# Condition products of tiles 1 to 7 as pairs on the two halves of TensorE's array, in 64 by 64 blocks, into two PSUM banks in turn

## The chip, the cores and the metric

One core of one Trainium2 chip runs the whole program. The metric is the device time of one execution in microseconds. The kernel before takes 431.17 us, the median of 3 runs (430.44 to 432.62).

## The reference, cut to what matters

`x` has 128 samples of 32 channels by 256 values. Each sample picks a 32 by 32 matrix by its index (the condition), and the products of sample and matrix feed a linear attention, an adapted projection and a gated feed-forward layer whose hidden values are kept two of four. The part that the change touches is the first line of the first function.

```python
def _L0_cond_ref(x, conditions, weights):
    w = weights[conditions]                      # 128 matrices of 32 x 32
    return jnp.einsum('bct,bcd->bdt', x, w)

def _L0_attn_ref(x, W_qkv, W_out):
    qkv = x @ W_qkv.T
    q, k, v = jnp.split(qkv, 3, axis=-1)         # then to 16 heads
    q, k = phi(q), phi(k)
    kv_cumsum, k_cumsum = jnp.cumsum(k * v, axis=2), jnp.cumsum(k, axis=2)
    out = q * kv_cumsum / (q * k_cumsum + EPS)
    return out @ W_out.T * HD ** (-0.5)

x = x + _L0_attn_ref(_L0_cond_ref(x, itok_B_1_198, L0_cond_weights), ...)
x = x + _L0_ffn_ref(_L0_cond2_ref(x, ...), ...)
```

## The kernel before, in words

The 4096 rows of `x` (sample and channel) are cut into 8 tiles of 512. A tile goes through these stages, each by a function of that name on TensorE, and helpers with the stage's name on ScalarE and VectorE:

- `cond` (L414): the condition products. The 512 rows of a tile are 4 groups of 128 rows, 4 samples each. `bdiag` holds for each group a 128 by 128 matrix with the four samples' 32 by 32 matrices on its diagonal and zeros elsewhere. For each half `h` of the 256 values and each group `g`, one float32 matmul has 128 columns of `x` as the stationary operand (the first of the two after the output) and the group's `bdiag` as the moving one, and writes 128 by 128 values into bank `cond{h}`. That is 8 matmuls to a tile; the last of each bank reports it (`cond_made`).
- `cond_hi` (L761, ScalarE) copies each bank, rounded to fp32r, to SBUF; `cond_lo` (L1181, VectorE) subtracts the copy from the banks, which leaves the rest. `cond_freed` then lets the projections start. All products but the condition's are made this way, as three fp32r products of high and low parts (`split_product`, L398 to L404).
- `project` (q, k, v), then the attention on VectorE, `out_proj`, `lora_in` and `adapted` (the adapted projection), `gate_up` (8 blocks), the choice of two of four on VectorE, and `down`.

The order of the work is written out by hand, engine by engine. In the steady state a step `i` (L645 on TensorE) opens with the condition products of tile `i + 2`, then does `gate_up(i, 0)` and the first projection `k0` of tile `i + 2`, and goes on mixing the stages of three tiles. The condition products of tiles 0 to 2 lie in `head` (L698), those of tiles 3 to 5 in `step_1` to `step_3`, those of tiles 6 and 7 in `step(4)` and `step(5)`.

What waits for the condition products besides: SyncE loads `bdiag` of the next tile when those of this tile are done (`load_bdiag`, L311), and the row tile that they read likewise (`load_xrow`, L306). A matmul waits for its bank: for tiles 1 and 2 until the tile before has left it, for later ones until the adapted projection of the tile two before has left it:

```python
for h in range(KH):
    if not is_first(t):
        pe.wait_ge(*(freed(t - 1, f"cond{h}") if t <= NEXT else freed(t - 2, f"ada{h}")))
    for g in range(GRP):
        last = nc.tensor.matmul(front_bank(t, f"cond{h}")[:, P * g:P * (g + 1)],
                                rows(t)[:, g, P * h:P * (h + 1)], bdiag[:, g, :], start=True, stop=True)
    last.then_inc(cond_made, 1)
```

Sizes: P = 128, NT = 512, KH = 2, GRP = 4, C = 32. `AHEAD` is tile 1 and `NEXT` tile 2; these two keep their high and low parts in `sparse` (L167) instead of `xc_hi` and `xc_lo`.

Of the kernel before, what the change touches and what calls it, by code (L numbers as in the profile page):

```python
# [13 lines left out]
P = 128  # L14
# [3 lines left out]
def adaln_attn_ffn(  # L18
# [30 lines left out]
    NT = 512  # L49
    TILES = ROWS // NT  # L50
    KH = T // P
    GRP = NT // P
# [20 lines left out]
    def table(t):  # L73
        return {0: BANK_FIRST, AHEAD: BANK_AHEAD, NEXT: BANK_NEXT}.get(t, BANK)
# [3 lines left out]
    def is_first(t):  # L78
        return t == 0

    def halves(h):
        return slice(0, KH) if h is None else slice(h, h + 1)

    def through(h):
        return KH if h is None else h + 1

    def count(h):
        return KH if h is None else 1

    AHEAD, NEXT = 1, 2  # L90
    CUT = 2
    WIN = 0.375

    def columns(c):
        return slice(0, NT) if c is None else slice(NT // CUT * c, NT // CUT * (c + 1))

    ctx = ExitStack()
    with ctx:
        def sb(name, shape, dt=F32):
            return ctx.enter_context(nc.sbuf_tensor(name, shape, dt))  # L100
# [4 lines left out]
        def sem(name):  # L105
            return ctx.enter_context(nc.semaphore(name))
# [31 lines left out]
        at = 0  # L138
# [12 lines left out]
        bdiag = sb("bdiag", [P, GRP, P])  # L151
# [15 lines left out]
        def cond_split(t):  # L167
            if t in (AHEAD, NEXT):
                own = slice(KH * (t - AHEAD), KH * (t - AHEAD + 1))
                return sparse[:, 0, own], sparse[:, 1, own]  # L170
            return xc_hi, xc_lo
# [29 lines left out]
        def rows(t):  # L201
            return xrow_ahead if t == AHEAD else xrow[:]
# [6 lines left out]
        def front_bank(t, name):  # L209
            n = table(t)[name]  # L210
            return all_ps[n // 2][:, n % 2]

        def front_banks(t, *names):
            a, b = table(t)[names[0]], table(t)[names[-1]]
            assert a // 2 == b // 2 and b - a == len(names) - 1
            return all_ps[a // 2][:, a % 2:b % 2 + 1]
# [18 lines left out]
        cond_made, phi_in_made, v_made, out_made, xa_made, ada_made = (  # L235
            sem(f"{n}_made") for n in ("cond", "phi_in", "v", "out", "xa_product", "ada"))
# [4 lines left out]
        xc_hi_made, at_hi_made, x1_hi_made, xa_hi_made, h2_hi_made = (  # L241
            sem(f"{n}_hi_made") for n in ("xc", "at", "x1", "xa", "h2"))
# [36 lines left out]
        def made(t, name):  # L279
            if name in PHI:  # L280
                return phi_in_made, 4 * t + PHI.index(name) + 1
            if name == "xa":
                return xa_made, t + 1
            return {"cond": cond_made, "v": v_made, "out": out_made, "ada": ada_made}[name[:-1]], KH * t + int(name[-1]) + 1

        def freed(t, name):
            if name in PHI:
                return phi_parts, 4 * t + PHI.index(name) + 1
            if name == "xa":
                return xa_freed, t + 1  # L290
            return {"cond": cond_freed, "v": v_freed, "out": x1_made, "ada": ada_freed}[name[:-1]], KH * t + int(name[-1]) + 1

        def rows_in(t):
            return (xrow_ahead_in, 16) if t == AHEAD else (xrow_in, 16 * (t if t > AHEAD else t + 1))
# [5 lines left out]
        def _(sp):  # L300
# [15 lines left out]
            def load_xcol(t):  # L316
                if not is_first(t):
                    sp.wait_ge(*freed(t - 1, "out1"))
                sp.dma_start(xcol[:], xcol_v[t]).then_inc(xcol_in, 16)
# [32 lines left out]
            for i in range(1, TILES - 1):  # L352
# [4 lines left out]
                load_xcol(i + 1)  # L357
            for c in range(CUT):
                sp.wait_ge(y_made, KH * (TILES - 1 + c + 1))
                sp.dma_start(y_v[TILES - 1][:, :, columns(c)], y[:, :, columns(c)]).then_inc(last_stored, 16)  # L360
            sp.wait_ge(last_stored, 16 * CUT)
            sp.wait_ge(y_stored, 16 * (TILES - 1))
# [34 lines left out]
        def _(pe):  # L397
# [16 lines left out]
            def cond(t):  # L414

                pe.wait_ge(*rows_in(t))
                if is_first(t):
                    pe.wait_ge(first_bdiag_made, BPG)
                else:
                    pe.wait_ge(bdiag_in, 16 * BPG * t)  # L420
                for h in range(KH):
                    if not is_first(t):

                        pe.wait_ge(*(freed(t - 1, f"cond{h}") if t <= NEXT else freed(t - 2, f"ada{h}")))
                    for g in range(GRP):
                        last = nc.tensor.matmul(front_bank(t, f"cond{h}")[:, P * g:P * (g + 1)],  # L426
                                                rows(t)[:, g, P * h:P * (h + 1)], bdiag[:, g, :], start=True, stop=True)
                    last.then_inc(cond_made, 1)


            BANK_BEFORE = {"k0": "cond0", "q0": "cond1", "k1": "k0", "q1": "q0", "v0": "k1", "v1": "q1"}
# [4 lines left out]
            def project(t, name):  # L436

                col = T * "qkv".index(name[0]) + P * int(name[1])
                if is_first(t):
                    if name == "k0":  # L440
                        pe.wait_ge(w_ready, QKV_SPLIT)
                elif t == AHEAD:
                    pe.wait_ge(*freed(t - 1, BANK_BEFORE_AHEAD[name]))
                elif t == NEXT:
                    pe.wait_ge(*freed(*BANK_BEFORE_NEXT[name]))
                else:
                    pe.wait_ge(*freed(t, BANK_BEFORE[name]))

                for k in range(KH):
                    if name == "k0":  # L450
                        pe.wait_ge(*freed(t, f"cond{k}"))
                    hi, lo = cond_split(t)
                    last = split_product(front_bank(t, name), [
                        (qkv_hi[:, k, col:col + P], qkv_lo[:, k, col:col + P], hi[:, k], lo[:, k])],
                        start=k == 0, stop=k == KH - 1)
                last.then_inc(made(t, name)[0], 1)

            def out_proj(t):
                if is_first(t):
                    pe.wait_ge(w_ready, OUT_SPLIT)  # L460
                for k in range(KH):
                    pe.wait_ge(at_ready, KH * t + k + 1)
                    for h in range(KH):
                        if k == 0 and t == 0:
                            pe.wait_ge(*freed(NEXT, f"cond{h}"))
                        elif k == 0 and t == TILES - 1:
                            pe.wait_ge(*freed(t - 1, f"ada{h}"))
                        elif k == 0:
                            pe.wait_ge(*freed(t + 1, f"v{h}"))
                        last = split_product(front_bank(t, f"out{h}"), [  # L470
                            (wo_hi[:, k, P * h:P * (h + 1)], wo_lo[:, k, P * h:P * (h + 1)], xc_hi[:, k], xc_lo[:, k])],
                            start=k == 0, stop=k == KH - 1)
                        if k == KH - 1:
                            last.then_inc(out_made, 1)
# [273 lines left out]
        def _(act):  # L748
# [10 lines left out]
                nc.scalar.copy(hi, raw).then_inc(w_hi_ready, 1)  # L759

            def cond_hi(t):  # L761
                for h in range(KH):
                    act.wait_ge(*made(t, f"cond{h}"))
                    if t > NEXT and h == 0:
                        act.wait_ge(*made(t - 2, "ada1"))
                    nc.scalar.copy(cond_split(t)[0][:, h], front_bank(t, f"cond{h}")).then_inc(xc_hi_made, 1)

            def phi_terms(t, s):

# [93 lines left out]

            def step_1():
                cond_hi(3)
                silu_gate(1, 0)
                silu_gate(1, 1)
# [36 lines left out]
            def step_2():  # L904
                exp_ln_set()
                guess_inverse(3)
                cond_hi(4)
                silu_set()
                silu_gate(2, 0)
# [36 lines left out]
            def step_3():  # L946
                exp_ln_set()
                guess_inverse(4)
                cond_hi(5)
                silu_set()  # L950
                silu_gate(3, 0)
# [220 lines left out]
        def _(dve):  # L1172
            def f32(ap):
                return ap.bitcast(F32)
# [6 lines left out]
            def cond_lo(t, h=None):  # L1181
                part = halves(h)
                dve.wait_ge(xc_hi_made, KH * t + through(h))
                names = [f"cond{n}" for n in range(KH)][part]
                hi, lo = cond_split(t)
                nc.vector.tensor_tensor(lo[:, part], front_banks(t, *names), f32(hi[:, part]),
                                        ALU.subtract).then_inc(cond_freed, count(h))

            def phi_sum(t, s):
# [132 lines left out]
            def select_count(i, m, c=None):  # L1322
# [8 lines left out]
                dve.wait_ge(sel_step, base + 5)  # L1331
                nc.vector.tensor_scalar(wins[:, cols], wins[:, cols], WIN, None, ALU.mult).then_inc(sel_step, 1)

# [421 lines left out]
```

## Time and profile before

| | |
|---|---|
| median of 3 runs | 431.17 us (430.44 to 432.62) |
| the profiled execution's own time | 431.96 us |
| its span, first to last instruction | 429.9 us |
| TensorE busy | 418.3 us, 97% |
| VectorE busy | 393.9 us, 92% |
| ScalarE busy | 250.6 us, 58% |
| condition matmuls (L426) | 128 records, 275 ns each, first at 10.7 us, last at 296.2 us |

How to read it: all rows come from one profiled execution. PE is TensorE's matmuls, PEld its weight loads, which run beside them; DVE is VectorE, ACT ScalarE, and a Q behind an engine's name is its instruction queue (SPq is SyncE's). A matmul's row gives its start and its whole length, through to its results; the next one may start long before that length is over, so the pace of a stretch is read from the distance between starts. A row with "x16" merges 16 records of one kind that follow one another. What stands in brackets is the engine's idle time before the row, and the work that ended it. "issue" is idle time that no recorded work of an engine ended.

### The profile page before, as it was taken

The numbers are of one execution on the slowest core, as the hardware profiler recorded it, in microseconds if no ns is written. First come the engines' busy times: TensorE is split into PE (matmuls) and PEld (weight loads), VectorE is DVE, ScalarE is ACT, GpSimd is POOL, SyncE is SP. The second block draws the span as 40 slices with busy tenths as digits, with TensorE's granted clock in tenths as the row PEclk, the third lists the DMA queues.
The fourth block names the chain that finished last, engine by engine and source line by source line (L and its number), as shares of the span: only waits on it lengthen the run. The fifth ranks groups of instructions, "written<-read, shape, count | busy, mean of one in ns | idle before, by whom it ended". The sixth has DMA issues, their size and how long they took to land.

```text
span 429.9 us, 5265 instructions
## 1 busy us (share of the span) xinstructions
PE 418.3 (97%) x1910; PEld 342.9 (80%) x1910; DVE 393.9 (92%) x489; ACT 250.6 (58%) x375; POOL 15.0 (3%) x20
## 2 busy tenths in 40 slices
PE   8879999999999999999999999999999999999995
PEld 3667878888888888888888888888888888888875
DVE  1798999999999999999999998998999999978996
ACT  2667765557736695567634888267861846525441
POOL 6000000000010000100000100010000100100010
PEclk9999999999999999999999999999999999999999
DMA  4982200040003400215000340203002200200022
GB/s 140 305 307 86 69 0 0 2 132 22 1 0 51 133 19 2 31 19 153 0 2 1 53 149 0 76 24 50 0 1 99 37 12 2 38 12 0 0 26 74
DMA packets 18010, 22.88 MB, mean 53 GB/s; under 512 B 5393, under 2 KB 11089, under 8 KB 17985
## 3 DMA queue, kind: packets, MB, share of 16 engines
q1 hardware_dynamic: 15104, 17.44, 12.4%
q0 software_dynamic: 2176, 4.26, 6.6%
q10 hardware_dynamic: 704, 0.85, 0.7%
q8 instruction: 15, 0.25, 0.2%
q14 instruction: 11, 0.08, 0.1%
HBM read 14.23 MB, written 8.32 MB: 52 GB/s over the span
## 4 chain that ended last, share of the span: by engine, by line
PE 78%; DVE 5%; issue 1%; ACT 1%; DVEq 0%; ACTq 0%
PE front_ps L403 7%; PE front_ps L402 7%; PE front_ps L401 7%; PE up_ps L401 6%; PE up_ps L403 6%; PE up_ps L402 6%; PE gate_ps L401 6%; PE gate_ps L403 6%; PE gate_ps L402 6%; PE down_ps L401 6%; PE down_ps L403 6%; PE down_ps L402 6%; PE front_ps L426 2%; DVE hid L1347 1%; DVE hid L1298 1%
## 5 line engine op out<-in xcount | busy, mean ns | idle before, releaser
L831 ACT ACTIVATE silu<-gate_ps 128x512 f32<-128x512 f32 x64 | 37.7, 595 | 29.4 <-PE gate_ps L403 29.2
L401 PE MATMUL up_ps<-h_lo,up_hi 128*128 128x512 f32 x128 | 49.9, 390 | 0.6 <-DVE hid L1298 0.6
L401 PE MATMUL gate_ps<-h_lo,gate_hi 128*128 128x512 f32 x128 | 50.3, 393 | 0.0
L402 PE MATMUL gate_ps<-h_hi,gate_lo 128*128 128x512 f32 x128 | 49.8, 389 | 0.0
L403 PE MATMUL gate_ps<-h_hi,gate_hi 128*128 128x512 f32 x128 | 49.8, 389 | 0.0
L403 PE MATMUL up_ps<-h_hi,up_hi 128*128 128x512 f32 x128 | 49.8, 389 | 0.0
L402 PE MATMUL up_ps<-h_hi,up_lo 128*128 128x512 f32 x128 | 49.8, 389 | 0.0
L401 PE MATMUL down_ps<-sparse,wd_hi 128*128 128x512 f32 (+1 forms) x120 | 45.9, 382 | 0.4 <-DVE sparse L1355 0.4
L403 PE MATMUL down_ps<-sparse,wd_hi 128*128 128x512 f32 (+1 forms) x120 | 45.8, 382 | 0.0
L402 PE MATMUL down_ps<-sparse,wd_lo 128*128 128x512 f32 (+1 forms) x120 | 45.8, 382 | 0.0
L1298 DVE TENSOR_TENSOR hid<-silu,up_ps 128x512 f32<-128x512 f32 x64 | 42.8, 680 | 3.0 <-PE up_ps L403 2.4
L840 ACT ACTIVATE mag<-hid 128x512 f32<-128x512 f32 x64 | 38.7, 629 | 7.3 <-DVE hid L1298 7.1
L1347 DVE SCALAR_TENSOR_TENSOR hid<-phi_ahead,hid 128x512 f32<-128x512 bf16 (+1 forms) x68 | 40.3, 655 | 0.2
L855 ACT CAST sparse<-hid 128x1024 fp32r<-128x1024 f32 (+1 forms) x32 | 31.8, 995 | 12.8 <-DVE hid L1347 12.5
L1355 DVE TENSOR_TENSOR sparse<-hid,sparse 128x1024 fp32r<-128x1024 f32 (+1 forms) x32 | 36.6, 1155 | 2.0 <-ACT sparse L855 1.7
L401 PE MATMUL front_ps<-xc_lo,early 128*128 128x512 f32 x92 | 35.8, 389 | 0.0
L402 PE MATMUL front_ps<-xc_hi,early 128*128 128x512 f32 x92 | 35.8, 389 | 0.0
L403 PE MATMUL front_ps<-xc_hi,early 128*128 128x512 f32 x92 | 35.8, 389 | 0.0
L815 ACT CAST xc_hi<-x 128x512 fp32r<-128x512 f32 x16 | 9.5, 617 | 36.0 <-DVE x L1259 36.0
L401 PEld LDWEIGHTS up_ps<-h_lo,up_hi 128*128 128x128 f32 x128 | 24.0, 188 | 6.0 <-DVE hid L1298 1.0
L401 PEld LDWEIGHTS gate_ps<-h_lo,gate_hi 128*128 128x128 f32 x128 | 24.0, 188 | 5.2 <-DVE h_lo L1286 0.5
L402 PEld LDWEIGHTS up_ps<-h_hi,up_lo 128*128 128x128 f32 x128 | 24.0, 188 | 5.0
(188 smaller groups left out, 899.0 us busy)
## 6 DMA issues: line engine op xcount, KB each, us to landing
xcol<-in_x_cols SPq DMA_DIRECT2D x8, 512.0 KB, 5.3
xrow<-in_x_rows SPq DMA_DIRECT2D x7, 512.0 KB, 3.6
out_y<-x SPq DMA_DIRECT2D x7, 512.0 KB, 3.1
out_y<-y POOLq DMA_DIRECT2D x7, 512.0 KB, 6.2
hid<-in_w_gate SPq DMA_DIRECT2D x1, 1024.0 KB, 8.2
hid<-in_w_up SPq DMA_DIRECT2D x1, 1024.0 KB, 10.2
mag<-in_w_qkv ACTq DMA_DIRECT2D x1, 768.0 KB, 5.0
x<-in_x_rows SPq DMA_DIRECT2D x1, 512.0 KB, 5.3
```

The lines of the kernel that those rows point to most:

```text
L401: nc.tensor.matmul(ps, w_hi, v_lo, start=start and n == 0, stop=False)
L402: nc.tensor.matmul(ps, w_lo, v_hi, start=False, stop=False)
L403: last = nc.tensor.matmul(ps, w_hi, v_hi, start=False, stop=stop and n == len(terms) - 1)
L426: last = nc.tensor.matmul(front_bank(t, f"cond{h}")[:, P * g:P * (g + 1)], rows(t)[:, g, P * h:P * (h + 1)], bdiag[:, g, :], start=True, s ...
L815: nc.scalar.copy(x1_hi[:, h], x1[:, h]).then_inc(x1_hi_made, 1)
L831: nc.scalar.activation(silu[:, b % 2], gate_ps[:, b % 2], ACT.Silu).then_inc(silu_made, 1)
L840: nc.scalar.activation(mag[:, m, j], hid[:, m, j], ACT.Abs).then_inc(mag_made, 1)
L855: nc.scalar.copy(sparse_hi[:, pair, columns(c)], hid[:, m, pair, columns(c)]).then_inc(sparse_hi_made, 1)
L1298: nc.vector.tensor_tensor(hid[:, m, j], silu[:, b % 2], up_ps[:, b % 2], ALU.mult).then_inc(hid_made, 1)
L1347: nc.vector.scalar_tensor_tensor(hid[:, m, j, cols], rank, bound, hid[:, m, j, cols], op, ALU.mult).then_inc(sparse_made, 1)
L1355: nc.vector.tensor_tensor(sparse_lo[:, pair, cols], hid[:, m, pair, cols], f32(sparse_hi[:, pair, cols]), ALU.subtract).then_inc(sparse_re ...
```

## The change

The condition products of tiles 1 to 7 are cut in two along the contraction. A group's `bdiag` is zero outside its 32 by 32 blocks, so its upper 64 rows only meet the first 64 output columns, and the lower 64 rows the last 64. Each matmul of 128 rows by 128 columns becomes two of 64 rows by 64 columns, on partitions 0 to 63 and 64 to 127, which use the upper and the lower half of the array's rows (array tiles of 64 by 128). The upper halves' results go to bank `cond0` and the lower ones' to `cond1`, in turn, so a bank now holds pieces of both halves `h`: `by_rows` and `cond_ps` give the copies on ScalarE and the subtraction on VectorE the matching views, in pieces of 64 columns. Both banks are waited for ahead of the first matmul, and both are reported at the last one. Tile 0 stays as it was.

```diff
@@ -209,6 +210,13 @@
+        def cond_ps(t, names):
+            ps = front_banks(t, *names)
+            return ps if is_first(t) else ps.rearrange("p a (m d) -> p a m d", d=HALF)
+
+        def by_rows(v):
+            return v.rearrange("p h n -> p (h n)").rearrange("p (m a d) -> p a m d", a=ROW_TILES, d=HALF)
...
@@ -416,16 +424,25 @@
                 else:
                     pe.wait_ge(bdiag_in, 16 * BPG * t)
-                for h in range(KH):
-                    if not is_first(t):
-
+                    for h in range(KH):
                         pe.wait_ge(*(freed(t - 1, f"cond{h}") if t <= NEXT else freed(t - 2, f"ada{h}")))
-                    for g in range(GRP):
-                        last = nc.tensor.matmul(front_bank(t, f"cond{h}")[:, P * g:P * (g + 1)],
-                                                rows(t)[:, g, P * h:P * (h + 1)], bdiag[:, g, :], start=True, stop=True)
-                    last.then_inc(cond_made, 1)
+                    for h in range(KH):
+                        for g in range(GRP):
+                            for a in range(ROW_TILES):
+                                own = slice(HALF * a, HALF * (a + 1))
+                                at = NT // KH * h + HALF * g
+                                last = nc.tensor.matmul(front_bank(t, f"cond{a}")[:, at:at + HALF],
+                                                        rows(t)[own, g, P * h:P * (h + 1)], bdiag[own, g, own],
+                                                        start=True, stop=True)
+                    last.then_inc(cond_made, KH)
...
@@ -759,11 +776,13 @@
-                    nc.scalar.copy(cond_split(t)[0][:, h], front_bank(t, f"cond{h}")).then_inc(xc_hi_made, 1)
+                    hi = cond_split(t)[0]
+                    nc.scalar.copy(hi[:, n] if is_first(t) else by_rows(hi)[:, n],
+                                   cond_ps(t, [f"cond{n}"])[:, 0]).then_inc(xc_hi_made, 1)
...
@@ -1183,7 +1202,9 @@
-                nc.vector.tensor_tensor(lo[:, part], front_banks(t, *names), f32(hi[:, part]),
+                if not is_first(t):
+                    hi, lo = by_rows(hi), by_rows(lo)
+                nc.vector.tensor_tensor(lo[:, part], cond_ps(t, names), f32(hi[:, part]),
                                         ALU.subtract).then_inc(cond_freed, count(h))
```

(`ROW_TILES, HALF = 2, P // 2`.) Here is TensorE around the condition products of tile 7 in `step(5)`, between the end of `down(4, 0)` and the start of `gate_up(5, 0)`, before:

```order
L402 MATMUL down_ps<-sparse,wd_lo 128x512
L403 MATMUL down_ps<-sparse,wd_hi 128x512
L426 MATMUL front_ps<-bdiag,xrow 128x128 [waits ada_freed,bdiag_in,xrow_in]
L426 MATMUL front_ps<-bdiag,xrow 128x128 x3
L426 MATMUL front_ps<-bdiag,xrow 128x128 [waits ada_freed]
L426 MATMUL front_ps<-bdiag,xrow 128x128 x3
L401 MATMUL gate_ps<-h_lo,gate_hi 128x512 [waits silu_made,ada_freed]
```

The same place in the changed kernel:

```order
L410 MATMUL down_ps<-sparse,wd_lo 128x512
L411 MATMUL down_ps<-sparse,wd_hi 128x512
L442 MATMUL front_ps<-bdiag,xrow 128x64 [waits ada_freed,bdiag_in,xrow_in]
L442 MATMUL front_ps<-bdiag,xrow 128x64 x15
L409 MATMUL gate_ps<-h_lo,gate_hi 128x512 [waits silu_made,ada_freed]
```

Eight matmuls of 128 columns have become sixteen of 64, and the wait between the two banks has moved ahead of the first; nothing else on TensorE has moved.

On ScalarE in the head, from the split of the adapter's weight to the second copy of tile 0's attention (`xc_hi<-tops`), around the copies of tile 2's condition products, before:

```order
L759 CAST lb_hi<-mag 128x256 [waits wproj_in]
L766 CAST sparse<-front_ps 128x512 [waits cond_made] x2
L783 ACTIVATE mag<-gate_ps 128x512 [waits w_ready,phi_in_made]
L784 ACTIVATE phi_ahead<-gate_ps 128x512
L811 CAST xc_hi<-tops 128x512 [waits phi_in_made,at_made]
L759 CAST gate_hi<-hid 128x8x128 [waits gate_in]
L811 CAST xc_hi<-tops 128x512 [waits phi_in_made,at_made]
```

In the changed kernel:

```order
L776 CAST lb_hi<-mag 128x256 [waits wproj_in]
L784 CAST sparse<-front_ps 128x8x64 [waits cond_made] x2
L802 ACTIVATE mag<-gate_ps 128x512 [waits w_ready,phi_in_made]
L803 ACTIVATE phi_ahead<-gate_ps 128x512
L830 CAST xc_hi<-tops 128x512 [waits phi_in_made,at_made]
L776 CAST gate_hi<-hid 128x8x128 [waits gate_in]
L830 CAST xc_hi<-tops 128x512 [waits phi_in_made,at_made]
```

The order is the same; the two copies are now in 8 pieces of 64, and both wait for the last condition matmul.

## Rows read from the trace of the kernel before

**Rows 1.** The page: span, busy time of two engines, granted clock by slices
```profile
span 429.9 us, 5265 instructions
PE 418.3 (97%) x1910; PEld 342.9 (80%) x1910; DVE 393.9 (92%) x489; ACT 250.6 (58%) x375; POOL 15.0 (3%) x20
...
PEclk9999999999999999999999999999999999999999
```

**Rows 2.** The page: shares of the chain that ended last, by engine
```profile
PE 78%; DVE 5%; issue 1%; ACT 1%; DVEq 0%; ACTq 0%
```

**Rows 3.** The chain in order of time (start us, us, what)
```profile
294.73 1.78 PE front_ps L426 x16
...
396.94 0.24 PE up_ps L403
397.27 0.70 DVE hid L1298
```

**Rows 4.** Window of one step, from tile 7's condition products to the next step
```profile
core 0: us, PE busy (x) PEld busy (x) DVE busy (x) ACT busy (x) POOL busy (x), PEclk, DMA share, GB/s
294.57:345.30 50.73, 50.73 (x233) 42.33 (x232) 47.12 (x56) 33.32 (x48) 1.20 (x1) 1.00 0.14 32
```

**Rows 5.** Timeline of TensorE's matmuls from 294 us
```profile
start us, us, engine line op out<-in xcount [idle before <-releaser]
294.34 0.39 PE L403 MATMUL down_ps<-sparse,wd_hi 128*128 128x512 f32 x1
294.57 1.95 PE L426 MATMUL front_ps<-bdiag,xrow 128*128 128x128 f32 x16
296.27 0.48 PE L401 MATMUL gate_ps<-h_lo,gate_hi 128*128 128x512 f32 x1
296.58 0.40 PE L402 MATMUL gate_ps<-h_hi,gate_lo 128*128 128x512 f32 x1
296.81 0.39 PE L403 MATMUL gate_ps<-h_hi,gate_hi 128*128 128x512 f32 x1
...
299.08 0.39 PE L401 MATMUL front_ps<-xc_lo,early 128*128 128x512 f32 x1
```

**Rows 6.** Timeline of TensorE's weight loads in the same stretch
```profile
294.34 1.98 PEld L426 LDWEIGHTS front_ps<-bdiag,xrow 128*128 128x128 f32 x16
296.24 0.19 PEld L401 LDWEIGHTS gate_ps<-h_lo,gate_hi 128*128 128x128 f32 x1
```

**Rows 7.** Timeline of loads and matmuls at 13.3 us, behind an idle stretch
```profile
13.34 0.19 PEld L401 LDWEIGHTS gate_ps<-xc_lo,early 128*128 128x128 f32 x1 [0.76 <-issue]
13.37 0.47 PE L401 MATMUL gate_ps<-xc_lo,early 128*128 128x512 f32 x1 [0.60 <-DVE xc_lo L1186]
...
13.44 0.19 PEld L402 LDWEIGHTS gate_ps<-xc_hi,early 128*128 128x128 f32 x1
13.67 0.40 PE L402 MATMUL gate_ps<-xc_hi,early 128*128 128x512 f32 x1
```

**Rows 8.** Timeline of matmuls of 256 columns at the end
```profile
420.59 0.28 PE L402 MATMUL front_ps<-sparse,wd_lo 128*128 128x256 f32 x1
420.71 0.28 PE L403 MATMUL front_ps<-sparse,wd_hi 128*128 128x256 f32 x1
```

**Rows 9.** Groups by line and shape: busy us, mean ns, idle before
```profile
L426 PE MATMUL front_ps<-bdiag,xrow 128*128 128x128 f32 x112 | 13.8, 276 | 1.9 <-issue 1.5 <-DVE bdiag L1609 0.4
```

**Rows 10.** Timeline of ScalarE and VectorE behind tile 7's condition products
```profile
295.65 0.58 ACT L766 CAST xc_hi<-front_ps 128x512 fp32r<-128x512 f32 x1 [2.02 <-PE front_ps L426]
296.55 0.59 ACT L766 CAST xc_hi<-front_ps 128x512 fp32r<-128x512 f32 x1 [0.31 <-PE front_ps L426]
...
297.24 1.23 DVE L1186 TENSOR_TENSOR xc_lo<-front_ps,xc_hi 128x1024 fp32r<-128x1024 f32 x1 [1.77 <-ACT xc_hi L766]
```

**Rows 11.** Waits of SyncE: waited for, us in total, times, longest
```profile
SPq L312 <- PE front_ps L426: 4.0, 1, 4.0
```

**Rows 12.** Timeline of SyncE, TensorE, ScalarE and VectorE in the head
```profile
23.88 1.80 SPq L314 DMA_DIRECT2D bdiag<-w_sel  x4
...
30.35 2.02 PE L426 MATMUL front_ps<-bdiag,xrow 128*128 128x128 f32 x16 [1.47 <-issue]
...
32.41 0.59 ACT L766 CAST sparse<-front_ps 128x512 fp32r<-128x512 f32 x1 [0.31 <-PE front_ps L426]
...
35.99 0.69 DVE L1248 TENSOR_TENSOR xc_lo<-tops,xc_hi 128x512 fp32r<-128x512 f32 x1 [0.77 <-ACT xc_hi L811]
37.04 1.23 DVE L1199 SCALAR_TENSOR_TENSOR phi_ahead<-mag,phi_ahead 128x1024 f32<-128x1024 f32 x1 [0.36 <-ACT phi_ahead L784]
```

More of the change, by code:

```diff
@@ L91, in adaln_attn_ffn @@
     CUT = 2
+    ROW_TILES, HALF = 2, P // 2
     WIN = 0.375
@@ L418, in cond @@
                     pe.wait_ge(first_bdiag_made, BPG)
+                    for h in range(KH):
+                        for g in range(GRP):
+                            last = nc.tensor.matmul(front_bank(t, f"cond{h}")[:, P * g:P * (g + 1)],
+                                                    rows(t)[:, g, P * h:P * (h + 1)], bdiag[:, g, :],
+                                                    start=True, stop=True)
+                        last.then_inc(cond_made, 1)
                 else:
                     pe.wait_ge(bdiag_in, 16 * BPG * t)
-                for h in range(KH):
-                    if not is_first(t):
+                    for h in range(KH):
                         pe.wait_ge(*(freed(t - 1, f"cond{h}") if t <= NEXT else freed(t - 2, f"ada{h}")))
-                    for g in range(GRP):
-                        last = nc.tensor.matmul(front_bank(t, f"cond{h}")[:, P * g:P * (g + 1)],
-                                                rows(t)[:, g, P * h:P * (h + 1)], bdiag[:, g, :], start=True, stop=True)
-                    last.then_inc(cond_made, 1)
+                    for h in range(KH):
+                        for g in range(GRP):
+                            for a in range(ROW_TILES):
[3 more added lines that the diff above has]
+                                                        rows(t)[own, g, P * h:P * (h + 1)], bdiag[own, g, own],
+                                                        start=True, stop=True)
+                    last.then_inc(cond_made, KH)
             BANK_BEFORE = {"k0": "cond0", "q0": "cond1", "k1": "k0", "q1": "q0", "v0": "k1", "v1": "q1"}
@@ L761, in cond_hi @@
             def cond_hi(t):
-                for h in range(KH):
-                    act.wait_ge(*made(t, f"cond{h}"))
-                    if t > NEXT and h == 0:
+                for n in range(KH):
+                    act.wait_ge(*made(t, f"cond{n}"))
+                    if t > NEXT and n == 0:
                         act.wait_ge(*made(t - 2, "ada1"))
-                    nc.scalar.copy(cond_split(t)[0][:, h], front_bank(t, f"cond{h}")).then_inc(xc_hi_made, 1)
+                    hi = cond_split(t)[0]
+                    nc.scalar.copy(hi[:, n] if is_first(t) else by_rows(hi)[:, n],
+                                   cond_ps(t, [f"cond{n}"])[:, 0]).then_inc(xc_hi_made, 1)
             def phi_terms(t, s):
```

## The prediction

> **What bounds the kernel now.** I read the page first. TensorE is busy for 97% of the span [rows 1], at a granted clock of 1.00 (the 2.4 GHz level) in every slice, and carries 78% of the chain that ended last, VectorE 5% [rows 2]. The chain in order of time [rows 3] shows where: it runs along TensorE through the condition products and on until the last up projection at 396.94 us; behind that it goes to VectorE (hid, then the selection) until the end. So whatever TensorE gains or loses ahead of 396.94 moves the end by as much, if no wait swallows it. The window over one whole step [rows 4] says that hardly anything is left to swallow: TensorE 50.73 of 50.73 us busy, VectorE 47.12. TensorE waits for nobody there, and the others have a few microseconds of room.
>
> Then the condition products themselves. The order shows 8 matmuls to a tile, the trace 16 records, so each float32 matmul runs as two, each with a weight load of its own. In tile 7 they begin at 294.57, and the load behind the last matmul starts at 296.24 [rows 5, 6]: fifteen steps in 1.67 us, 0.111 us a step, and 16 x 0.111 = 1.78 us for the tile, which is also the chain's figure [rows 3]. Seven tiles change, so 12.5 us of the kernel are at stake, and half of it would be 6.2.
>
> **What sets the 0.111 us.** Two things take that long. The load: where TensorE had stood idle [rows 7], the first load starts at 13.34 and the next at 13.44, with no matmul under way; the second matmul follows 13.44 by 0.23, one full matmul, so the first began when its load was done. A load of 128 columns takes about 0.10 to 0.11 us. The matmul: with 256 columns, the starts lie 0.12 us apart [rows 8], with 512 columns 0.23 [rows 5]; a condition matmul of 128 float32 columns costs as much as 256 of those, some 0.11. Load and matmul run side by side and tie.
>
> **The change part by part.** *The array is halved.* A tile now has 16 matmuls in the program, so 32 loads and 32 matmuls in the trace. A matmul streams 64 columns in place of 128: about 0.056 us (half of 0.111, an estimate). A load still has 128 columns (the stationary operand is rows(t)[own, g, P*h:P*(h+1)]); only its partitions fall from 128 to 64. No row of the trace has a load of fewer partitions, or two loads at once, so I bound a tile from both sides. Best: a half's load is half as dear and both halves run side by side, 16 x 0.056 = 0.89 us, 0.89 less. Middle: a load costs what it cost, and the two halves load and multiply side by side, 16 loads in each at 0.111 = 1.78 us, no change. Worst: loads go one behind the other, 32 x 0.111 = 3.55 us, 1.78 more. I take the middle: nearest are the load after idle and the 16 steps [rows 6, 7], whose column count does not change, and the halves have partitions and a PSUM bank of their own.
>
> The Trainium skill bears on this twice. "TensorE: Matmul & The Clock Gate", section LDWEIGHTS, says that a load's time goes by its columns and not by the rows of the contraction, and gives 128 columns / 1.2 GHz, 107 ns; by it the best case falls away and the sum lies between middle and worst. The load after idle [rows 7] agrees on the 0.10 to 0.11; that fewer partitions don't help, no run here shows.
>
> *Changing the division of the array.* If TensorE has to run empty before the halves and again behind them, a matmul's tail is exposed at each end. A 512-column matmul lasts 0.39 us with starts 0.23 apart [rows 5], a condition matmul 0.276 with 0.111 [rows 6, 9]: tails of 0.16 us each. Bounds: 0 (no emptying), and 0.16 plus a load of 0.11 that can't run ahead, at both ends, 0.54 us a tile. I take the tails alone, 0.32 us: they are measured, while the load may still run ahead.
>
> "TensorEngine Tiling (Array Packing)", section Key Properties, in the Trainium skill states that changing the tiling mode drains TensorE, and that different tiles may load and multiply in parallel; by it the drain is certain and the sum is the one taken here.
>
> *Both banks are reported at the last matmul.* Before, ScalarE copied bank 0 while bank 1 was made: 295.65, then 296.55 [rows 10]. Now both copies start behind the last matmul, so the second ends 0.58 us later, and so does VectorE's subtraction (297.24 to 298.47 becomes about 299.05, counted from the end of the products). The projection that waits for it starts at 299.08 [rows 5]: 0.61 us of room, just enough. VectorE waited 1.77 us there, so its queue loses a wait, not work. Price in the steps: 0 (bounds: 0, and some 0.1 a tile where the pieces of 64 columns read slower). In the head there is less room. The bdiag load of tile 2 is issued at 23.88, once tile 1's products are done (SyncE waited 4.0 us for them [rows 11]), and tile 2's products wait for it until 30.35 [rows 12]; so a longer tile 1 counts in full, through the DMA. For tile 2, ScalarE goes straight from its second copy (32.41) into work that VectorE stands waiting for, 0.77 us at 35.99 and 0.36 us at 37.04 [rows 12]: I count the 0.58 us in full (bounds 0 and 0.58).
>
> *Joint wait for both banks before the first matmul, and the copies in pieces of 64.* Nothing: the same number of copies of the same size, on engines with room [rows 4].
>
> **Sum.** 7 x (0 + 0.32) + 0.58 = 2.8 us. The profiled execution took 431.96 us (span 429.9 [rows 1]), so 434.8 by its clock; it stands 0.79 over the median of the three runs, 431.17, so I forecast **434.0 us**. Within this case the time lies between 431.2 (no emptying, the head's wait hidden) and 435.5 (7 x 0.54 + 0.58 = 4.4).
>
> **The rivals.**
> *Loads in single file.* TensorE takes its loads one at a time, whichever half they are for; or the halving has no effect at all and the 32 pairs run like ordinary ones. Then 7 x 1.78 = 12.5 and 0.58 more: 444.2 us, 446.5 with the tails. For it: in every row a load starts only when the matmul before it has started [rows 6, 7], and a matmul's two loads follow one another on the same half. Against it: nothing that these rows could show, since no two loads in them use different parts of the array.
> *Loads half in step.* The second load of a half holds up the first of the other half, and each pair overlaps only in part: 2.2 to 2.6 us a tile, a quarter to half of the way from middle to worst. 7 x 0.4 to 7 x 0.8, and the 0.58 and the tails: 437 to 440 us.
> *Faster.* The array's halves work at the same time and the load is not what sets the 0.111 us: the matmul is. 7 x 0.89 = 6.2 less, 0.58 more, up to 2.3 for tails: 425.5 to 427.8 us. It decides as soon as a half's load costs under some 0.1 us or is hidden altogether. For it: load and matmul tie, so either may be the one that binds, and VectorE at 47.12 of 50.73 us [rows 4] could follow a step that is 0.9 us shorter. Against it: the load after idle [rows 7], whose 128 columns stay. "TensorEngine Tiling (Array Packing)", section Theoretical Speedup, in the Trainium skill promises up to 2x for contractions of 64 or fewer and is this rival's rule.
>
> **Chances.** A measurement of this kernel can tell about 0.5% (2.2 us) from no change. The forecast's case has 0.42, and the limit of 433.3 divides it: 0.20 within, 0.22 slower. Half in step 0.10, single file 0.28, faster 0.18; 0.02 for a change that nothing shows. Together: faster 0.18, same 0.22, slower 0.60. The range leaves out the better part of the faster case and single file with full tails: 427.5 to 446.
>
> **What would show it.** In a tile of the profile after: 32 loads and 32 matmuls on the condition line, and the time from the first to the next gate matmul. About 1.8 us and a bit says that halves load side by side; 3.5 us single file; 0.9 that the load was never the limit. The two copies on ScalarE should lie back to back behind the last product. The gap between the last 512-column matmul and the first condition matmul, 0.23 us now, should grow by the tail if TensorE empties. Wrong altogether is the forecast if the products' stretch shrinks, or if the first projection starts to wait for VectorE by more than 0.1 us in tiles 6 and 7.

## The result

The changed kernel takes 434.46 us (median of 8 runs, 433.5 to 437.75) against 431.68 us for the kernel before in the same runs: 2.8 us more between the medians. The ratio is given as 1.0077, 95% interval 1.0057 to 1.0096, which is 2.5 to 4.1 us. The forecast was 434.0 and slower; the sign and the size held, and so did the pace of the products; the price of the late report did not, neither in the steps nor in the head.

The page after: span, busy time, granted clock, and the chain's shares, as in [rows 1, 2].

```profile
span 432.5 us, 5496 instructions
PE 419.7 (97%) x2022; PEld 342.7 (79%) x2022; DVE 394.0 (91%) x489; ACT 250.1 (58%) x375; POOL 15.0 (3%) x20
...
PEclk9999999999999999999999999999999999999999
...
PE 78%; DVE 5%; issue 1%; ACT 1%; DVEq 0%; ACTq 0%
```

Nothing has changed sides: TensorE still sets the end, at the same clock, and there are 112 more matmul records, 16 for each of seven tiles. The timeline of TensorE's matmuls at tile 7 answers to [rows 5]:

```profile
296.42 0.39 PE L411 MATMUL down_ps<-sparse,wd_hi 128*128 128x512 f32 x1
296.74 2.00 PE L442 MATMUL front_ps<-bdiag,xrow 64*128 64x64 f32 x32
298.67 0.50 PE L409 MATMUL gate_ps<-h_lo,gate_hi 128*128 128x512 f32 x1
299.01 0.39 PE L410 MATMUL gate_ps<-h_hi,gate_lo 128*128 128x512 f32 x1
```

A handy measure for every run below is the **passage**: from the start of the last 512-column matmul before a tile's products to the start of the second gate matmul behind them. It holds the products and whatever surrounds them. Before, it was 294.34 to 296.58, 2.24 us [rows 5]. Now it is 296.42 to 299.01, **2.59 us**: 0.35 more. Tiles 3 to 7 all show the same.

How the loads lie in it, in two narrow windows of the weight loads, 0.11 us apart (each row merges the four loads that touch its window):

```profile
296.85 0.30 PEld L442 LDWEIGHTS front_ps<-bdiag,xrow 64*128 64x128 f32 x4
...
296.95 0.31 PEld L442 LDWEIGHTS front_ps<-bdiag,xrow 64*128 64x128 f32 x4
```

A load alone lasts 0.19 us. Four in 0.31 are two pairs, 0.11 apart, and the two loads of a pair, one for each half, start almost together. So a half keeps the old pace of 0.11 us a load, and the two halves do it side by side: 16 steps, as before.

The ledger, by how far matmuls of the same place lie behind those of before in the two traces: 0.50 us at the wait for x1 in the head, five times 0.35 in tiles 3 to 7, and 0.15 each in the steps of tiles 6 and 7 at one more place (below). Together 2.55 of the 2.6 us by which the spans differ. The wait for x1 is the first matmul of `lora_in` of tile 0, which needs VectorE's low part of x1, the sum of `x` and the attention's output. Before:

```profile
42.60 0.47 PE L401 MATMUL gate_ps<-xc_lo,la_hi 128*128 128x512 f32 x1 [0.68 <-DVE xc_lo L1265]
```

After, with the start of tile 2's products, which was 30.35 before [rows 12]:

```profile
30.38 2.00 PE L442 MATMUL front_ps<-bdiag,xrow 64*128 64x64 f32 x32 [0.98 <-issue]
...
43.10 0.47 PE L409 MATMUL gate_ps<-xc_lo,la_hi 128*128 128x512 f32 x1 [0.96 <-DVE xc_lo L1286]
```

From the start of tile 2's products to this matmul it is 12.25 us before and 12.72 after.

The copies and the subtraction behind tile 7's products (timelines of ScalarE and of VectorE) answer to [rows 10]:

```profile
298.79 1.07 ACT L784 CAST xc_hi<-front_ps 128x512 fp32r<-128x512 f32 x2 [3.06 <-PE front_ps L442]
...
299.96 1.23 DVE L1207 TENSOR_TENSOR xc_lo<-front_ps,xc_hi 128x1024 fp32r<-128x1024 f32 x1 [2.40 <-ACT xc_hi L784]
```

The copies stand back to back; a pair of them takes 1.07 us, not 1.18, so the second ends 0.48 us later than one copy alone would, not 0.58.

### The profile page after: what moved, and what is told of

The parts are those of the page before. It is cut to its first block, busy times and chain, and to the rows that moved or that the text cites. A ratio compares the mean times of both kernels' runs of the same rounds, so it can differ in the third digit from the quotient of the medians.

```text
span 432.5 us, 5496 instructions
## 1 busy us (share of the span) xinstructions
PE 419.7 (97%) x2022; PEld 342.7 (79%) x2022; DVE 394.0 (91%) x489; ACT 250.1 (58%) x375; POOL 15.0 (3%) x20
## 4 chain that ended last, share of the span: by engine, by line
PE 78%; DVE 5%; issue 1%; ACT 1%; DVEq 0%; ACTq 0%
PE front_ps L409 7%; PE front_ps L410 7%; PE front_ps L411 7%; PE gate_ps L409 6%; PE up_ps L409 6%; PE up_ps L410 6%; PE up_ps L411 6%; PE gate_ps L410 6%; PE gate_ps L411 6%; PE down_ps L409 6%; PE down_ps L410 6%; PE down_ps L411 6%; PE front_ps L442 2%; DVE hid L1368 1%; DVE hid L1319 1%
```

## The experiments

My theory at this point: a load of 128 columns, at 0.11 us, sets the pace of the condition products with or without the halves; the halves load side by side, which only makes up for their double number; and what is lost is the change of the array's division, with the late report of both banks behind it. The rivals: the matmul sets the pace; the loads' overlap has nothing to do with the halves; the late report is the loss, or the division is free.

### What sets the step: half the columns on the whole array

The kernel before, with only the first 64 of each group's 128 moving columns in tiles 1 to 7; the other output columns are left out.

```diff
-    last = nc.tensor.matmul(front_bank(t, f"cond{h}")[:, P * g:P * (g + 1)],
-                            rows(t)[:, g, P * h:P * (h + 1)], bdiag[:, g, :], ...)
+    n = P if is_first(t) else P // 2
+    last = nc.tensor.matmul(front_bank(t, f"cond{h}")[:, P * g:P * g + n],
+                            rows(t)[:, g, P * h:P * (h + 1)], bdiag[:, g, 0:n], ...)
```

> The kernel before, where the condition matmuls of tiles 1 to 7 use the whole array and stream only the first 64 of each group's 128 moving columns (the other 64 output columns are left out). Theory (the load of 128 stationary columns sets the step of 0.111 us): steps stay at 0.11 us, 16 to a tile, and the time at 431 to 432.5 us. Rival (the matmul's streaming sets the step): steps of about 0.056 us, 0.89 us less in each of 7 tiles, 425 to 428 us.

Measured: 430.84 us, ratio 1.0008 (0.9974 to 1.0042). The timeline of its matmuls at tile 7:

```profile
293.56 0.39 PE L403 MATMUL down_ps<-sparse,wd_hi 128*128 128x512 f32 x1
293.79 1.89 PE L427 MATMUL front_ps<-bdiag,xrow 128*128 128x64 f32 x16
295.49 0.48 PE L401 MATMUL gate_ps<-h_lo,gate_hi 128*128 128x512 f32 x1
295.80 0.39 PE L402 MATMUL gate_ps<-h_hi,gate_lo 128*128 128x512 f32 x1
```

The passage is 2.24 us, to the hundredth that of before, with half the matmul's work gone. So the load sets the step by itself, and with that falls the rival by which the change would have been faster: halving the columns that stream brings nothing while 128 columns are loaded for each matmul. Whether 128 streamed columns would set the same 0.11 us if the load were shorter, as the tie that was read from the rows of before says, this run can't tell.

### Whether the halves are what runs side by side

The changed kernel with the loop over the halves outermost, so that neighbours in the order use the same half.

```diff
-    for h in range(KH):
-        for g in range(GRP):
-            for a in range(ROW_TILES):
+    for a in range(ROW_TILES):
+        for h in range(KH):
+            for g in range(GRP):
```

> The changed kernel with the loop over the halves outermost: a tile's 16 matmuls of the upper half, then the 16 of the lower half. Theory (the halves load and multiply side by side only because neighbours in the order use different halves; on one half the loads stand behind one another at 0.111 us): 32 steps of 0.111 us, 3.55 us a tile in place of 1.78, so about 1.8 us more for each of 7 tiles than the changed kernel: 446 to 448 us. Rival (TensorE overlaps any two neighbours, whichever half they use): as the changed kernel, 434 to 435 us.

Measured: 447.11 us (2 runs), ratio 1.0359 (1.0298 to 1.042). The timeline of matmuls at tile 4, then a narrow window of its loads:

```profile
147.98 0.39 PE L411 MATMUL down_ps<-sparse,wd_hi 128*128 128x512 f32 x1
148.30 3.39 PE L442 MATMUL front_ps<-bdiag,xrow 64*128 64x64 f32 x32
151.62 0.50 PE L409 MATMUL gate_ps<-h_lo,gate_hi 128*128 128x512 f32 x1
151.96 0.39 PE L410 MATMUL gate_ps<-h_hi,gate_lo 128*128 128x512 f32 x1
```

```profile
148.85 0.52 PEld L442 LDWEIGHTS front_ps<-bdiag,xrow 64*128 64x128 f32 x4
```

Four loads take 0.52 us here (three steps of 0.11 and the last load's 0.19), against 0.31 in the changed kernel. On one half, loads stand in single file; only loads for different halves overlap. The passage is 3.98 us, 1.39 over the changed kernel where I expected 1.8: around the turn from the upper half to the lower one, from 149.80 to 150.08, the trace shows six starts about 0.056 us apart, so there loads of both halves overlapped. Of the 13.7 us by which the span exceeds the changed kernel's, about 9 are that. The rest, some 4.8, I had not expected; it is in the last section. So the time lies in the range of the theory partly by luck: a smaller loss than expected in the products, and another one on top.

### What changing the division costs by itself

Two versions of the kernel before, each with one small bf16 matmul ahead of the condition products of tiles 1 to 7, on the upper half of the array or on the whole of it:

```diff
+    if h == 0:      # upper half
+        nc.tensor.matmul(front_bank(t, "cond0")[:, 0:P // 2], idle[0:P // 2, 0:P], idle[0:P // 2, 0:P // 2], ...)
```
```diff
+    if h == 0:      # whole array
+        nc.tensor.matmul(front_bank(t, "cond0")[:, 0:P // 2], idle[:, 0:P], idle[:, 0:P // 2], ...)
```

> The kernel before, with one small bf16 matmul of 64 columns on the upper half of the array (zeros, overwritten at once) ahead of the condition products of tiles 1 to 7; the products themselves use the whole array as before. Theory (changing the division of the array costs about 0.17 us each time, 0.35 us for there and back): with 0.05 us for the matmul itself 0.35 to 0.45 us more in each of tiles 3 to 7 in the trace, and 433.5 to 435 us in all. Rival (the change of division is free, the extra comes from the halves' own work): as the run that has the same matmul on the whole array, within 0.05 us a tile.

> The same as the run with the small matmul on the upper half, but on the whole array, so that the division never changes. Theory: only the matmul's own 0.03 to 0.1 us a tile, 431.7 to 432.5 us. Rival (any small extra matmul between two kinds costs as much): 0.35 us a tile and 433.5 us or more.

Measured: 433.6 us, ratio 1.0062 (1.0029 to 1.0096), with the upper half; 432.98 us, ratio 1.0032 (1.0005 to 1.0059), with the whole array. The intervals overlap; the traces tell the two apart. Matmuls at tile 7, with the upper half:

```profile
295.10 0.39 PE L403 MATMUL down_ps<-sparse,wd_hi 128*128 128x512 f32 x1
295.43 0.20 PE L426 MATMUL front_ps<-idle 64*128 64x64 bf16 x1
295.56 2.05 PE L429 MATMUL front_ps<-bdiag,xrow 128*128 128x128 f32 x16
...
297.68 0.39 PE L402 MATMUL gate_ps<-h_hi,gate_lo 128*128 128x512 f32 x1
```

With the whole array:

```profile
294.56 0.39 PE L403 MATMUL down_ps<-sparse,wd_hi 128*128 128x512 f32 x1
294.79 0.20 PE L426 MATMUL front_ps<-idle 128*128 128x64 bf16 x1
294.83 2.03 PE L429 MATMUL front_ps<-bdiag,xrow 128*128 128x128 f32 x16
...
296.93 0.40 PE L402 MATMUL gate_ps<-h_hi,gate_lo 128*128 128x512 f32 x1
```

The passages are 2.58 and 2.37 us. The small matmul itself costs 0.13, a little over the 0.03 to 0.1 that were expected, and the time on the whole array lies above its range too. Going to another division and back costs 0.21 more. The division is not free. But it is not 0.35 either: on the way there the small matmul starts 0.33 us behind the 512-column one in place of 0.23, on the way back the next starts 0.13 behind it in place of 0.04, so about 0.1 each way. The rest of the 0.35 in the changed kernel, some 0.14, no run takes apart. What the traces show there is that the float32 loads no longer run ahead:

```profile
296.74 1.86 PEld L442 LDWEIGHTS front_ps<-bdiag,xrow 64*128 64x128 f32 x32 [0.35 <-issue]
```

The first load starts at 296.74, with the first matmul, 0.32 behind the 512-column matmul, whereas before it started with that matmul, at 294.34 [rows 6]. It starts 0.07 us before the end that the trace gives the 512-column matmul (296.42 and 0.39 more; such ends are modelled), so of that matmul's tail of 0.16 us some 0.09 is exposed.

### The late report alone

The kernel before with the whole array, but with both banks waited for first and both reported at the last matmul.

```diff
+    if not is_first(t):
+        for h in range(KH):
+            pe.wait_ge(*(freed(t - 1, f"cond{h}") if t <= NEXT else freed(t - 2, f"ada{h}")))
     for h in range(KH):
-        if not is_first(t):
-            pe.wait_ge(*(freed(t - 1, f"cond{h}") if t <= NEXT else freed(t - 2, f"ada{h}")))
...
-        last.then_inc(cond_made, 1)
+        if is_first(t):
+            last.then_inc(cond_made, 1)
+    if not is_first(t):
+        last.then_inc(cond_made, KH)
```

> The kernel before, whole array and 128 columns, with two things of the change alone: both banks of tiles 1 to 7 are waited for ahead of the first matmul, and both are reported at the last one. Theory (what the changed trace showed beyond the products' own stretch): the second copy on ScalarE ends about 0.48 us later; TensorE loses about 0.3 us at the wait for x1 in the head and about 0.15 us each in the steps of tiles 6 and 7, behind the q1 projection: 432.0 to 432.7 us, 0.3 to 1.0 over before. Rival (the late report is hidden and all of the change's 2.8 us is the array's division): 431.7 us, nothing lost at those places in the trace.

Measured: 433.02 us, ratio 1.003 (1.0016 to 1.0044), so 0.7 to 1.9 us: a loss, with a time above the theory's range (432.0 to 432.7). The passage at tile 7 is that of before (296.18 to 298.43, 2.25). In the head, from the start of tile 2's products to the wait for x1, it is 12.74 us:

```profile
31.31 2.02 PE L426 MATMUL front_ps<-bdiag,xrow 128*128 128x128 f32 x16 [2.07 <-issue]
...
44.05 0.47 PE L401 MATMUL gate_ps<-xc_lo,la_hi 128*128 128x512 f32 x1 [1.15 <-DVE xc_lo L1268]
```

That is the 12.72 of the changed kernel. In the traces of the six kernels that report tile 2's banks one by one it is 12.20 to 12.28. So the late report costs 0.47 us in the head, by itself, and the longer products of the halves add nothing to it there. The copies in pieces of 64 cost nothing either; in full rows a pair takes the same 1.07 us:

```profile
298.39 1.07 ACT L769 CAST xc_hi<-front_ps 128x512 fp32r<-128x512 f32 x2 [2.94 <-PE front_ps L426]
```

In the steps TensorE loses further on, at the first matmuls of the v1 projection of tile 7, which waits until ScalarE has taken q1 out of its bank:

```profile
313.08 0.39 PE L403 MATMUL front_ps<-xc_hi,early 128*128 128x512 f32 x1
313.38 0.50 PE L401 MATMUL front_ps<-xc_lo,early 128*128 128x512 f32 x1
313.72 0.40 PE L402 MATMUL front_ps<-xc_hi,early 128*128 128x512 f32 x1
```

Before, at the same place:

```profile
311.10 0.39 PE L403 MATMUL front_ps<-xc_hi,early 128*128 128x512 f32 x1
311.32 0.39 PE L401 MATMUL front_ps<-xc_lo,early 128*128 128x512 f32 x1
311.55 0.39 PE L402 MATMUL front_ps<-xc_hi,early 128*128 128x512 f32 x1
```

Two starts are 0.30 and 0.34 us apart in place of 0.23, 0.18 lost; with a slip of 0.08 at k0 and smaller ones it is 0.37 in each of the steps of tiles 6 and 7. With the 0.47 of the head that makes 1.2 us, inside the interval; the theory had 0.3 and 0.15. In the changed kernel the same place shows 0.23 and 0.34:

```profile
313.54 0.39 PE L411 MATMUL front_ps<-xc_hi,early 128*128 128x512 f32 x1
313.77 0.50 PE L409 MATMUL front_ps<-xc_lo,early 128*128 128x512 f32 x1
314.11 0.39 PE L410 MATMUL front_ps<-xc_hi,early 128*128 128x512 f32 x1
```

It loses less. The likely reason is that TensorE is held up for some 0.2 us behind its last product, after the report has gone out, which gives ScalarE and VectorE that much more room: the copies start 0.12 us behind the first gate matmul there (298.79 and 298.67), and 0.28 with the late report alone (298.39 and 298.11).

### The halves in tiles 3 to 7 alone

The changed kernel with `t <= NEXT` in place of `is_first(t)` wherever it chooses between the two ways, so that tiles 1 and 2 stay as before.

> The changed kernel with the halves in tiles 3 to 7 alone; tiles 1 and 2 are made as before. Theory: 0.35 us more in each of five tiles and 0.15 us more in tiles 6 and 7, nothing in the head: about 2.0 us over before, 433.3 to 434.2 us. Rival (the head, where ScalarE's copies stand on the path, carries most of the 2.8 us): 432.7 us or less.

Measured: 433.82 us, ratio 1.0063 (1.0044 to 1.0082), 2.4 us over its runs of before, where 2.0 were expected; the expectation's time is met. The passage at tile 7 is 2.59 us (294.56 to 297.15), as in the changed kernel. The steps carry most of the loss. For tiles 1 and 2 the difference of the two ratios leaves 0.0014, about 0.6 us, but the intervals overlap. The spans of single traces can't tell it: tile 2's products wait for a DMA, and their start scatters from 28.6 to 31.3 us between these runs. The stretch behind that start can, and gave 0.47.

### A version that beats both: quarters

If the columns of the load set the step, and parts of the array work side by side, then the stationary columns have to be halved too. Each product of a half is cut once more, for output partitions 0 to 63 and 64 to 127:

```diff
-    last = nc.tensor.matmul(front_bank(t, f"cond{a}")[:, at:at + HALF],
-                            rows(t)[own, g, P * h:P * (h + 1)], bdiag[own, g, own], ...)
+    for q in range(2):
+        out = slice(HALF * q, HALF * (q + 1))
+        cut = P * h + HALF * q
+        last = nc.tensor.matmul(front_bank(t, f"cond{a}")[out, at:at + HALF],
+                                rows(t)[own, g, cut:cut + HALF], bdiag[own, g, own], ...)
```

> The changed kernel with each 64 by 64 product of a half cut once more along the stationary columns: two matmuls with 64 stationary columns each, for output partitions 0 to 63 and 64 to 127, so that four quarters of the array are in use and a tile has 64 loads and 64 matmuls in the trace. Theory (a load's time goes by its columns and sets the step; parts of the array work side by side, but changing the division costs 0.35 us a tile): steps of about 0.056 us, a stretch of some 0.9 us plus 0.35, so about 0.5 us less than before in each of tiles 3 to 7 and 428 to 430 us in all, faster than both kernels. Rival A (two column halves of one row half load in single file): 0.111 us a step as in the changed kernel, 434 to 435 us. Rival B (the order of 128 records binds, 0.007 us or more for each): a stretch of 1.0 to 1.8 us, 430 to 434 us.

> The same quarters in tiles 3 to 7 alone, tiles 1 and 2 as before. Theory: five times 0.5 us less than before, 428.5 to 429.5 us; each tile's trace as in the run with quarters in all tiles. Rival A and B as there: 433 to 434 us, or 431 to 433 us.

Measured: 430.31 us, ratio 0.9975 (0.9963 to 0.9987), with quarters in tiles 1 to 7; 429.77 us, ratio 0.9965 (0.995 to 0.998), with quarters in tiles 3 to 7. Both are faster than the kernel before, by 1.1 and 1.5 us by the ratios; that is little, but both intervals leave out 1. Matmuls at tile 7 of the first, then a narrow window of its loads:

```profile
291.62 0.39 PE L411 MATMUL down_ps<-sparse,wd_hi 128*128 128x512 f32 x1
291.94 1.16 PE L445 MATMUL front_ps<-bdiag,xrow 64*64 64x64 f32 x64
293.03 0.50 PE L409 MATMUL gate_ps<-h_lo,gate_hi 128*128 128x512 f32 x1
293.37 0.39 PE L410 MATMUL gate_ps<-h_hi,gate_lo 128*128 128x512 f32 x1
```

```profile
292.11 0.27 PEld L445 LDWEIGHTS front_ps<-bdiag,xrow 64*64 64x64 f32 x12
```

Twelve loads in 0.27 us, where one of 64 columns lasts 0.135: four at a time, 0.06 us apart. The passage is 1.75 us, 0.49 less than before; 64 pairs cost less than 16 did. Both times still lie above what the expectations gave (428 to 430, and 428.5 to 429.5). Five tiles of 0.49 would be 2.5 us, and three places take back 0.5 to 0.6 of it, the v1 projections of tiles 6 and 7 and one in tile 3's step; whether that is the late report or only that TensorE now comes there earlier, no run separates. The clock has a part in it too (last section): six of the twelve executions with quarters in all tiles have a mean granted clock of 0.995 or 0.996, and the other six a median of 429.75 us, inside the range; the ten at 0.999 or 1.00 of the second kernel have 429.62. In the head, what quarters bring is lost in the scatter of tile 2's DMA.

These kernels halve the stationary columns of a product whose moving columns were halved already. No run has 64 stationary columns against all 128 moving ones, so whether the load's columns alone would have been enough stays open.

## Why the prediction was right, step by step

**What bounds the kernel**: held. What a passage gained or lost in tiles 3 to 7 was still there at the end, in every trace.

**The array is halved, no change in the products' pace**: right, and the middle was taken for the right reason. The load keeps its 128 columns, and half as many partitions don't make it cheaper; the run with half the columns shows that the load sets the 0.111 us, and the two orders of the halves show the overlap. (One reading was loose: behind the idle stretch a matmul's row starts at 13.37, ahead of the second load [rows 7], so the 0.10 was not taken "with no matmul under way". The run with half the columns gives the figure without it.) The Trainium skill's rule that a load goes by its columns ("TensorE: Matmul & The Clock Gate", LDWEIGHTS) is borne out on both sides: 64 partitions in place of 128 leave a load at 0.11 us, 64 columns in place of 128 go with a step of 0.06. The Trainium skill's "TensorEngine Tiling (Array Packing)", Key Properties, is borne out in the two statements that the prediction drew on, parallel loads (pairs 0.11 us apart) and a price for changing the division (0.21 us there and back). The factor of up to 2 that the Trainium skill gives for a dimension of 64 or fewer ("TensorEngine Tiling (Array Packing)", Theoretical Speedup) did not show when the contraction was halved: the passage went from 2.24 to 2.59 us, since the length of the contraction was not what this stretch waited for.

**Changing the division, 0.32 us a tile**: 0.35 measured, from other parts, so its closeness is luck as well. I put it down to two matmul tails of 0.16 us. The runs show about 0.1 us each way for the change, 0.21 together, as only part of a tail is exposed. The other 0.14 goes with float32 loads that no longer run ahead, a part that I had kept for the upper bound; no run shows it by itself. Nor is it paid in tiles 1 and 2: TensorE stands idle ahead of them, so only the way back is left, and behind them it waits for VectorE at x1 anyway.

**The late report**: this is the step that failed, twice, in opposite directions. "Price in the steps: 0" was read at the first wait, k0, and k0 has no wait indeed (301.30 to 301.53, the usual 0.23). But the delay goes on through VectorE and ScalarE to the v1 projection, where it costs 0.15 us in each of tiles 6 and 7 (with the late report alone k0 slips as well). In the head I counted 0.58 for the copies and 0.32 for each of two tiles, 1.2 us. The traces show 0.47: two copies end 0.48 later, not 0.58, and tile 1's longer products cost nothing, since the bdiag load behind them (23.89 against 23.88) is as early as before. The errors, some 0.3 us too little in the steps and 0.7 too much in the head, cancel in part, so the sum of 2.8 owes its closeness partly to luck.

**Rivals**: single file is what happens when the order lets neighbours use the same half (steps of 0.11 us, 447 us in all). Half in step did not happen, though a matmul's two loads do follow one another on one half. Faster fell with the first experiment; in the quarters its idea lives on, with the load cut instead of the stream.

## What to carry to other kernels

Before cutting a small matmul into parts of the array, find out whether its load or its stream sets the pace (the first load after an idle stretch gives the one; a run with half the moving columns settles it), and cut the side that does: here fewer moving columns brought nothing until the stationary ones were fewer too. Count what surrounds the stretch, some 0.35 us for going to another division and back between float32 matmuls, against what it saves. And when a report moves to the end of a stretch, look for its price not at the first wait behind it but at the tightest one, which in the steps was five projections later here, at v1 and not at k0, and in the head at x1.

## What had not been expected of the hardware

In the profiled execution of the run with one half after the other the clock fell, and in no other profiled one (their means are 0.999 or 1.00). The windows of three stretches behind a tile's products and one of the products themselves:

```profile
core 0: us, PE busy (x) PEld busy (x) DVE busy (x) ACT busy (x) POOL busy (x), PEclk, DMA share, GB/s
91.40:94.80 3.40, 3.40 (x34) 3.27 (x33) 3.40 (x4) 0.00 (x0) 0.00 (x0) 1.00 0.00 0
94.80:98.00 3.20, 3.20 (x9) 2.52 (x9) 1.56 (x3) 1.93 (x4) 0.00 (x0) 0.52 0.56 176
...
204.10:207.70 3.60, 3.60 (x10) 2.85 (x10) 1.82 (x2) 2.36 (x3) 0.00 (x0) 0.53 0.56 173
...
258.30:262.30 4.00, 4.00 (x12) 3.15 (x12) 2.77 (x3) 2.58 (x4) 0.00 (x0) 0.57 0.66 205
```

While one half works alone, with a load of 0.11 us for every 64 columns, TensorE counts as busy throughout (3.40 of 3.40 us), at the full clock. Behind it, in three of the five tiles of the steps, the granted clock falls to about half, the 1.2 GHz level, though TensorE goes straight on with 512-column matmuls; their starts are then 0.43 us apart (95.28 and 95.70 below), not 0.23.

```profile
95.28 0.63 PE L410 MATMUL gate_ps<-h_hi,gate_lo 128*128 128x512 f32 x1
95.70 0.63 PE L411 MATMUL gate_ps<-h_hi,gate_hi 128*128 128x512 f32 x1
```

Each fall costs about 1.6 us, the 4.8 that were left open above. In the profiled execution of the changed kernel the same products in 1.9 us, side by side, leave the clock at 1.00.

The order can't be the whole cause, though. Both executions of this kernel have a mean granted clock of 0.988 or 0.989, but four of the eight of the changed kernel have 0.991 to 0.996 too, and four of the 25 of the kernel before that were taken beside this run 0.995 or 0.996; those four took 433.2 to 433.9 us, the other 21 a median of 431.1. Where in the kernel their clock fell no trace shows, and what lets it fall stays open: no run here varied it by itself.
